# Graph attention layer on one core: the first slot of each message row weighed on ScalarE and added on GpSimd, and unread rows of sums left out of the scatter

## Chip, core and metric

The kernel runs on one core of one Trainium2 chip. The metric is the device time of one execution in microseconds.

## The reference

The inputs are 3125 nodes with 256 features and 103125 edges, every edge used in both directions. After a layer norm, three branches are added to x: a typed graph attention layer, a linear attention mix and, on their sum, a mixture of experts. Only the graph attention bears on this change, and of it the sums for one direction:

```python
att = einsum('ehd,ed->eh', k, q.sum(axis=1)) / SQRT_DK      # 4 heads
att = seg_softmax(att, col, n)                              # over a node's edges
res = (v * att[:, :, None]).reshape(-1, H * DK)             # 4 x 56 features
res = concatenate([res, e0], axis=1)                        # 32 more, not weighed
agg = segment_sum(res, col, num_segments=n) + segment_sum(res_i, row, num_segments=n)
```

## The kernel before, in words

The edges are sorted by node and packed into slots: a row holds W = 4 slots, all of one node, and a tile has 128 rows; there are T1 = 226 tiles. `prepare` makes the lists, `pass_one` gathers keys and values, sums the first direction, and writes for each slot a message of 260 floats (4 attention scores, 224 values, 32 features of the edge's time) to the DRAM tensor `messages`. `pass_two` reads these messages, turns the scores into weights and sums the second direction. `finish` and `experts` come after it. Only `pass_two` (L1714) changes.

`pass_two` works in sets of SET = 4 tiles, 57 sets, with MSGS = 4 buffers for a set's messages. Each engine has its own program with a queue of its own, written out in the order in which it runs, and waits on semaphores:

- ScalarE issues the loads of the messages three sets ahead (`load`, L1792: a set is 2080 KB), turns the scores of a set into weights (`weights`, L1801 and L1803, Exp), and copies the sums of each tile from PSUM to one of OUTS = 4 buffers (`take_out`, L1808). That copy waits for the sums (`s_agg`) and for the scatter that used the buffer four tiles before (`s_st`).
- VectorE finds the maxima of each node's scores (`row_maxima`, L1829; scans forward and backward, L1838 and L1844; `scores`, L1851 and L1853), and for each tile makes a 128x128 one-hot matrix of the row's node (L1857) and multiplies the values of all four slots with their weights (`weigh`, L1861, 128x896). One-hot matrices have two buffers.
- TensorE turns the maxima (L1890, L1896) and sums each tile's rows by node: the one-hot matrix as weights, and the four slots one after the other into one PSUM bank (`add_up`, L1905 for the last slot with five columns more, L1907 for the other three). An f32 matmul is two instructions of weight load and two of matmul in the trace.
- GpSimd scatters the 128 rows of sums of a tile, 265 floats each, into `part_rows` in DRAM (L1782), by the list `spot`. In a tile only the first rows belong to nodes; `spot` sends the others to 512 spare rows at the end of `part_rows`, past row DIRS * KROWS - 1, which are never read. The part below that row was zeroed in `prepare`.

The order between engines is held by `s_pay` (a tile is weighed), `s_agg` (summed), `s_ev` (copied) and `s_st` (scattered). TensorE may be four tiles ahead of `take_out` (SUMS = 4). What each engine does for a tile is in the lines

```python
nc.vector.tensor_tensor(v, v, bc(m[:, :, 0:HEADS], 3, DK), ALU.mult).then_inc(s_pay, 1)   # L1861
for j in range(W - 1):
    mm = nc.tensor.matmul(psA[t % SUMS][:, 0:MSG], oh[t % 2][:, :], msg[q % MSGS][:, i, j, :], start=False, stop=j == W - 2)
nc.scalar.copy(wout[t % OUTS][:, :], psA[t % SUMS][:, 0:PAYW]).then_inc(s_ev, 1)           # L1808
```

Of the kernel before, what the change touches and what calls it, by code (L numbers as in the profile page):

```python
# [11 lines left out]
ALU = mybir.AluOpType  # L12
# [3 lines left out]
P = 128  # L16
# [15 lines left out]
DIRS = 2  # L32
PAIR = DIRS * HI
W = 4
T1 = 226
# [98 lines left out]
def wait(eng, sem, value):  # L134

    if not isinstance(value, int) or value > 0:
        eng.wait_ge(sem, value)
# [1570 lines left out]
MSGS = 4  # L1708
SUMS = 4
OUTS = 4  # L1710
SOON = 4


def pass_two(nc, dr, kp, sem):  # L1714
# [5 lines left out]
    with ExitStack() as ctx:  # L1720
        def ring(name, count, shape, dt=F32):
            return [ctx.enter_context(nc.sbuf_tensor(f"{name}_b{u}", shape, dt)) for u in range(count)]
# [5 lines left out]
        msg = [v[:, :, 0:W * MSG].rearrange("p t (s c) -> p t s c", s=W) for v in wide]  # L1728
        mi = [v[:, :, W * MSG:W * MSG + HEADS + 1] for v in wide]
        flag = ring("flag", 1, [SH, SETS, 2, P])[0]  # L1730
        oh = ring("oh", 2, [P, P])
        rm = ring("rm", 2, [P, SET, HEADS])
        fwd = ring("fwd", 2, [SH, P])
        top = ring("top", 2, [SH, P])
# [15 lines left out]
        s_mi = sem("s_mi")  # L1750
        s_isl = sem("s_isl")
        s_w = sem("s_w")
        s_pay = sem("s_pay")
        s_agg = sem("s_agg")
        s_ev = sem("s_ev")
        s_st = [sem(f"s_st{u}") for u in range(OUTS)]
# [1 line left out]

        def tiles(q):
            return range(q * SET, min(T1, q * SET + SET))  # L1760

        def count(q):
            return len(tiles(q))
# [12 lines left out]

        @block.gpsimd
        def _(pool):
            for t in range(T1):
                u = t % OUTS  # L1780
                pool.wait_ge(s_ev, t + 1)
                pool.indirect_dma_start(out=part_d, out_offset=bass.IndirectOffsetOnAxis(ap=spot[:, t:t + 1], axis=0),  # L1782
                                        in_=wout[u][:, :], in_offset=None).then_inc(s_st[u], 16)
            for u in range(OUTS):
                pool.wait_ge(s_st[u], 16 * len(range(u, T1, OUTS)))

        @block.scalar
        def _(act):
            def load(q):
                u, n = q % MSGS, count(q)  # L1790
                wait(act, s_agg, (q - MSGS + 1) * SET)
                act.dma_start(wide[u][:, 0:n, 0:W * MSG],  # L1792
                              msg_d[q * SET * P * W:(q * SET + n) * P * W, :].rearrange("(t p s) c -> p t (s c)", p=P, s=W)).then_inc(s_msg[u], 16)

            for q in range(2):
                load(q)

            def weights(q):
                u, n = q % 2, count(q)
                wait(act, s_agg, (q - MSGS + 1) * SET)  # L1800
                nc.scalar.copy(mi[q % MSGS][:, 0:n, HEADS], isl[:, 1, q * SET:q * SET + n]).then_inc(s_isl, 1)  # L1801
                act.wait_ge(s_z, q + 1)
                nc.scalar.activation(msg[q % MSGS][:, 0:n, :, 0:HEADS], z[u][:, 0:n, :, :], ACT.Exp, scale=SCALE).then_inc(s_w, 1)  # L1803

            def take_out(t):
                act.wait_ge(s_agg, t + 1)
                wait(act, s_st[t % OUTS], 16 * (t // OUTS))
                nc.scalar.copy(wout[t % OUTS][:, :], psA[t % SUMS][:, 0:PAYW]).then_inc(s_ev, 1)  # L1808

            load(2)  # L1810
            weights(0)
            for q in range(SETS):
                if q + 3 < SETS:
                    load(q + 3)
                ts = tiles(q)
                for t in ts[:-1]:
                    take_out(t)
                if q + 1 < SETS:
                    weights(q + 1)
                take_out(ts[-1])  # L1820

        @block.vector
        def _(dve):
            link = Chain(dve, s_dve)

            def row_maxima(q):
                n = count(q)
                dve.wait_ge(s_msg[q % MSGS], 16 * (q // MSGS + 1))
                nc.vector.tensor_reduce(rm[q % 2][:, 0:n, :], msg[q % MSGS][:, 0:n, :, 0:HEADS].rearrange("p t s h -> p t h s"), AX.X, ALU.max).then_inc(s_rm, 1)  # L1829

            def forward(q):
                n = count(q) * HEADS
                if q == 0:
                    dve.wait_ge(s_soon, 16 * SET)
                if q == SOON:
                    dve.wait_ge(s_flag, 16 * (SET + T1 % SET))
                dve.wait_ge(s_rmT, q + 1)
                return link.post(nc.vector.tensor_tensor_scan(fwd[q % 2][0:n, :], flag[0:n, q, 0, :], top_ps[q % 2][0:n, 0:P], -BIG, ALU.min, ALU.max))  # L1838

            def backward(q, have_fwd):  # L1840
                n = count(q) * HEADS
                link.until(have_fwd)
                wait(dve, s_m, q - 1)
                nc.vector.tensor_tensor_scan(top[q % 2][0:n, ::-1], flag[0:n, q, 1, ::-1], fwd[q % 2][0:n, ::-1], -BIG, ALU.min, ALU.max).then_inc(s_top, 1)  # L1844

            def scores(q):
                u, n = q % 2, count(q)
                m = m_ps[u][:, 0:n * HEADS].rearrange("p (t h) -> p t h", h=HEADS)
                dve.wait_ge(s_m, q + 1)
                wait(dve, s_w, q - 1)  # L1850
                nc.vector.tensor_tensor(z[u][:, 0:n, :, :], msg[q % MSGS][:, 0:n, :, 0:HEADS], bc(m, 2, W), ALU.subtract).then_inc(s_z, 1)  # L1851
                wait(dve, s_agg, (q - MSGS + 1) * SET)
                nc.vector.tensor_tensor(mi[q % MSGS][:, 0:n, 0:HEADS], m, bc(isl[:, 1, q * SET:q * SET + n], 2, HEADS), ALU.mult).then_inc(s_mi, 1)  # L1853

            def weigh(q, t):
                wait(dve, s_agg, t - 1)
                nc.vector.tensor_scalar(oh[t % 2][:, :], iota[:, 0:P], rloc[:, 1, t:t + 1], None, ALU.is_equal)  # L1857
                dve.wait_ge(s_w, q + 1)
                m = msg[q % MSGS][:, t - q * SET, :, :]
                v = m[:, :, HEADS:HEADS + VW].rearrange("p s (h d) -> p s h d", h=HEADS)  # L1860
                nc.vector.tensor_tensor(v, v, bc(m[:, :, 0:HEADS], 3, DK), ALU.mult).then_inc(s_pay, 1)  # L1861

            row_maxima(0)
            backward(0, forward(0))
            scores(0)
            for q in range(SETS):
                ts = tiles(q)
                more = q + 1 < SETS
                if more:
                    row_maxima(q + 1)  # L1870
                weigh(q, ts[0])
                if more:
                    have_fwd = forward(q + 1)
                weigh(q, ts[1])
                if more:
                    backward(q + 1, have_fwd)
                for t in ts[2:3]:
                    weigh(q, t)
                if more:
                    scores(q + 1)  # L1880
                for t in ts[3:]:
                    weigh(q, t)

        @block.tensor
        def _(pe):
            def turn(q):
                n = count(q) * HEADS
                pe.wait_ge(s_rm, q + 1)
                wait(pe, s_top, q - 1)
                nc.tensor.transpose(top_ps[q % 2][0:n, 0:P], rm[q % 2][:, 0:count(q), :].rearrange("p t h -> p (t h)"), ident[:, :]).then_inc(s_rmT, 1)  # L1890

            def turn_back(q):
                n = count(q) * HEADS
                pe.wait_ge(s_top, q + 1)
                wait(pe, s_mi, q - 1)
                nc.tensor.transpose(m_ps[q % 2][:, 0:n], top[q % 2][0:n, :], ident[0:n, 0:n]).then_inc(s_m, 1)  # L1896

            def add_up(q, t):
                i = t - q * SET
                if i == 0:  # L1900
                    pe.wait_ge(s_mi, q + 1)
                    pe.wait_ge(s_isl, q + 1)
                pe.wait_ge(s_pay, t + 1)
                wait(pe, s_ev, t - SUMS + 1)
                nc.tensor.matmul(psA[t % SUMS][:, 0:PAYW], oh[t % 2][:, :], wide[q % MSGS][:, i, (W - 1) * MSG:W * MSG + HEADS + 1], start=True, stop=False)  # L1905
                for j in range(W - 1):
                    mm = nc.tensor.matmul(psA[t % SUMS][:, 0:MSG], oh[t % 2][:, :], msg[q % MSGS][:, i, j, :], start=False, stop=j == W - 2)  # L1907
                mm.then_inc(s_agg, 1)

            turn(0)  # L1910
            turn_back(0)
            for q in range(SETS):
                ts = tiles(q)
                more = q + 1 < SETS
                if more:
                    turn(q + 1)
                for t in ts[:2]:
                    add_up(q, t)
                if more:
                    turn_back(q + 1)  # L1920
                for t in ts[2:]:
                    add_up(q, t)
# [891 lines left out]
```

## Time and profile before

| what | value |
|---|---|
| median of 3 runs | 5770.07 us (5759.08 to 5781.29) |
| profiled execution | 5773.85 us |
| its span | 5772.0 us, mean granted TensorE clock 0.692 |
| busy over the span | TensorE 59%, VectorE 61%, ScalarE 35%, GpSimd 58% |
| second pass, first to last scatter | 4602.6 to 5069.8 us |
| DMA in it (4600 to 5070 us) | 143.63 MB, 306 GB/s |

The span runs from the first to the last instruction of the profiled execution. Busy shares over the whole span mix five stages with different limits, so the second pass is read by itself: from windows of 50 us, from the groups of its instructions by line, and from the waits, where a line says which engine stood still, for whom, how long in total and how often. GpSimd's scatter is a DMA_INDIRECT, of which the row shows what GpSimd does for it and not the transfer.

### The profile page before, as it was taken

Reading aid. Unit: us, or ns where it says so; the run is one execution under the profiler, and the core shown is the slowest. Engines: PE = TensorE matmul, PEld = TensorE weight load, DVE = VectorE, ACT = ScalarE, POOL = GpSimd, SP = SyncE. Lnnn points to the kernel's source line nnn. Section 1 sums busy time; section 2 is a strip of 40 time slices with the busy share of each in tenths; the row PEclk is TensorE's granted clock in tenths of the full one; section 3 lists DMA queues with packets and bytes.
Section 4 is the critical chain, followed back from the end, with each engine's and each line's share of the span. In section 5 each row is a group of like instructions: output and inputs, shape, how many; then the busy total and the mean of one; then the engine's idle time right before and its main releaser. Section 6 shows DMA issues by size and latency. Waiting matters only on the chain. (4 is left out here: it accounts for less than half of the span.)

```text
span 5772.0 us, 64371 instructions
## 1 busy us (share of the span) xinstructions
PE 3415.6 (59%) x18356; PEld 2339.6 (41%) x18356; DVE 3535.5 (61%) x7860; ACT 2040.3 (35%) x4414; POOL 3346.5 (58%) x3131
## 2 busy tenths in 40 slices
PE   6544555665657555545555554555554599956695
PEld 4322332332324333333333333333333377744594
DVE  7563444444457766767676776677666677767524
ACT  8422222222211444444444444444444322202232
POOL 0375666666621776777677776677676565523352
PEclk9655665655568666676667666666666699977597
DMA  5344665655222666555565555555556689937585
GB/s 147 119 131 122 172 167 158 182 161 158 73 59 75 189 194 175 166 168 177 172 195 168 164 168 164 164 164 166 163 166 161 180 310 324 325 91 247 165 247 184
DMA packets 585993, 992.92 MB, mean 172 GB/s; under 512 B 140696, under 2 KB 381017, under 8 KB 585630
## 3 DMA queue, kind: packets, MB, share of 16 engines
q0 software_dynamic: 151824, 411.87, 23.7%
q1 hardware_dynamic: 333844, 325.84, 20.7%
q10 hardware_dynamic: 99977, 251.09, 12.7%
q8 instruction: 155, 2.54, 0.2%
q14 instruction: 193, 1.57, 0.1%
HBM read 612.82 MB, written 375.69 MB: 171 GB/s over the span
## 5 line engine op out<-in xcount | busy, mean ns | idle before, releaser
L633 POOL DMA_INDIRECT records<-stage,pos x806 | 892.2, 1107 | 701.8 <-DVE stage L903 465.5
L1530 POOL DMA_INDIRECT messages<-stg_a,rec_a x904 | 947.6, 1048 | 485.3 <-issue 264.0
L1522 POOL DMA_INDIRECT kv_a<-kvq_rows,rec_a x904 | 949.6, 1050 | 431.6 <-issue 308.3
L1680 PE MATMUL psA_a<-pay_a,oh_a 128*128 128x260 f32 (+1 forms) x1808 | 818.8, 630 | 0.6 <-ACT wout_a L1551 0.6
L1673 PE MATMUL small_a<-ident,top_a 5*128 5x5 f32 x226 | 57.0, 252 | 1240.4 <-DVE top_a L1651 837.6
L1680 PEld LDWEIGHTS psA_a<-pay_a,oh_a 128*128 128x128 f32 x1808 | 539.3, 312 | 130.8 <-issue 1.3
L889 DVE TENSOR_TENSOR pick<-psO,oh 128x357 f32<-128x357 f32 x248 | 113.1, 498 | 769.3 <-remote 612.7
L683 ACT ACTIVATE rings<-psE 128x512 bf16<-128x512 f32 x496 | 232.5, 516 | 929.8 <-remote 710.6
L1673 PEld LDWEIGHTS small_a<-ident,top_a 5*128 5x128 f32 x226 | 37.2, 165 | 1283.6 <-DVE top_a L1651 857.4
L1650 DVE TENSOR_TENSOR_SCAN fwd_a<-flag_a,small_a 4x128 f32<-4x128 f32 x226 | 91.2, 403 | 723.2 <-remote 710.4
L1782 POOL DMA_INDIRECT part_rows<-wout_b,spot x226 | 268.9, 1190 | 233.5 <-ACT wout_b L1808 202.7
L1158 PE MATMUL psE<-notyet,identb 128*128 128x512 bf16 x496 | 206.0, 480 | 295.2 <-ACT rings L683 175.3
L1551 ACT COPY wout_a<-psA_a 128x265 f32<-128x265 f32 x226 | 86.1, 381 | 777.3 <-DMA types<-in_node_type_dram 452.1
L1907 PE MATMUL psA_b<-msg_b,oh_b 128*128 128x260 f32 x1356 | 337.3, 384 | 0.0
L1181 PE MATMUL psO<-oh,rings 128*128 128x51 bf16 x1612 | 215.9, 211 | 128.1 <-issue 127.9
L1571 ACT ACT_TABLE_LOAD x225 | 288.7, 1283 | 4.0
L1546 ACT ACT_TABLE_LOAD x225 | 288.7, 1283 | 4.0
L1907 PEld LDWEIGHTS psA_b<-msg_b,oh_b 128*128 128x128 f32 x1356 | 259.0, 191 | 43.4
L1622 DVE TENSOR_TENSOR prod_a<-kv_a,q1s_a 128x896 f32<-128x896 f32 x226 | 247.6, 1096 | 24.2 <-DVE q1s_a L1619 0.5
L1861 DVE TENSOR_TENSOR msg_b<-msg_b 128x896 f32<-128x896 f32 x226 | 246.4, 1090 | 12.9 <-ACT msg_b L1803 12.3
L1179 PE MATMUL psO<-ilo,rings 64*128 64x51 bf16 x1612 | 182.9, 205 | 114.4 <-issue 114.2
L1624 DVE TENSOR_REDUCE att_a<-prod_a 128x16 f32<-128x896 f32 x226 | 245.4, 1086 | 7.7
(502 smaller groups left out, 8605.1 us busy)
## 6 DMA issues: line engine op xcount, KB each, us to landing
messages<-zimg ACTq DMA_DIRECT2D x56, 2080.0 KB
msg_b<-messages ACTq DMA_DIRECT2D x56, 2080.0 KB
win_a<-kvq_rows SPq DMA_DIRECT2D x226, 236.0 KB
WA<-in_L_ffn_w_dram SPq DMA_DIRECT2D x66, 512.0 KB
part_rows<-wout_a SPq DMA_DIRECT2D x226, 132.5 KB
rings<-lo_keys SPq DMA_DIRECT2D x124, 208.0 KB
kv_a<-kvq_rows,rec_a POOLq DMA_INDIRECT x904
messages<-stg_a,rec_a POOLq DMA_INDIRECT x904
```

The costliest lines, as they stand in the source:

```text
L633: pool.indirect_dma_start(out=rec_d, out_offset=bass.IndirectOffsetOnAxis(ap=pos1[:, t:t + 1], axis=0), in_=stage[:, t, :], in_offset=None ...
L683: nc.scalar.activation(same[g % 2][:, d, b, :].rearrange("p b e -> p (b e)"), psE[d][:, 0:(b.stop - b.start) * P], ACT.Relu).then_inc(s_sa ...
L1522: pool.indirect_dma_start(out=kv[u][:, j, :], out_offset=None, in_=kvq_d, in_offset=bass.IndirectOffsetOnAxis(ap=at[:, j, 4:5], axis=0)).t ...
L1530: pool.indirect_dma_start(out=msg_d, out_offset=bass.IndirectOffsetOnAxis(ap=at[:, j, 5:6], axis=0), in_=stg[t % 4][:, j, :], in_offset=No ...
L1546: nc.scalar.activation(pay[t % 2][:, :, 0:HEADS], z[t % 2][:, :, :], ACT.Exp, scale=SCALE).then_inc(s_w, 1)
L1571: nc.scalar.activation(stg[t % 4][:, :, HEADS:HEADS + TD], fr[t % 3][:, :, 2, :], ACT.Sin, scale=turn)
L1622: have_prod = link.post(nc.vector.tensor_tensor(prod[:, :, :, :], k[:, :, 0:VW].rearrange("p s (h d) -> p s h d", h=HEADS), bc(q[:, :, :], ...
L1624: nc.vector.tensor_reduce(att1[:, :, :], prod[:, :, :, :], AX.X, ALU.add).then_inc(s_att1, 1)
L1680: mm = nc.tensor.matmul(psA[:, 0:n], oh[t % 2][:, :], pay[t % 2][:, j, 0:n], start=j == 0, stop=j == W - 1)
L1782: pool.indirect_dma_start(out=part_d, out_offset=bass.IndirectOffsetOnAxis(ap=spot[:, t:t + 1], axis=0), in_=wout[u][:, :], in_offset=None ...
L1861: nc.vector.tensor_tensor(v, v, bc(m[:, :, 0:HEADS], 3, DK), ALU.mult).then_inc(s_pay, 1)
L1907: mm = nc.tensor.matmul(psA[t % SUMS][:, 0:MSG], oh[t % 2][:, :], msg[q % MSGS][:, i, j, :], start=False, stop=j == W - 2)
```

## The change

ScalarE multiplies the four heads of a row's first slot (index 0) with their weights, in four activations of 56 elements (`weigh_first`). VectorE multiplies the other three slots. When both are done for a tile, GpSimd adds the first slot (all 260 columns) to the second (`add_first`), in place. TensorE sums slot 3, then 2, then 1, and waits ahead of the last for the add (`s_two`). ScalarE and GpSimd do their new work two tiles ahead of `take_out` and the scatter of a tile. In ScalarE's queue `weights` of the next set moves one `take_out` forward. One-hot matrices get four buffers. The scatter gets a bound, so that rows whose place is past DIRS * KROWS - 1 are left out without an error.

```diff
+HOTS = 4
-        oh = ring("oh", 2, [P, P])
+        oh = ring("oh", HOTS, [P, P])
+        def slot(t, j):
+            return msg[t // SET % MSGS][:, t % SET, j, :]
         def _(pool):
+            def add_first(t):
+                pool.wait_ge(s_first, t + 1)
+                pool.wait_ge(s_pay, t + 1)
+                nc.gpsimd.tensor_tensor(slot(t, 1), slot(t, 1), slot(t, 0), ALU.add).then_inc(s_two, 1)
+            add_first(0)
+            add_first(1)
             for t in range(T1):
                 u = t % OUTS
+                if t + 2 < T1:
+                    add_first(t + 2)
                 pool.wait_ge(s_ev, t + 1)
                 pool.indirect_dma_start(out=part_d, out_offset=bass.IndirectOffsetOnAxis(ap=spot[:, t:t + 1], axis=0),
-                                        in_=wout[u][:, :], in_offset=None).then_inc(s_st[u], 16)
+                                        in_=wout[u][:, :], in_offset=None,
+                                        bounds_check=DIRS * KROWS - 1, oob_is_err=False).then_inc(s_st[u], 16)
...
+            def weigh_first(t):
+                act.wait_ge(s_w, t // SET + 1)
+                v = slot(t, 0)
+                for h in range(HEADS):
+                    at = slice(HEADS + h * DK, HEADS + (h + 1) * DK)
+                    last = nc.scalar.activation(v[:, at], v[:, at], ACT.Copy, scale=v[:, h:h + 1])
+                last.then_inc(s_first, 1)
...
+            weigh_first(0)
+            weigh_first(1)
             for q in range(SETS):
                 if q + 3 < SETS:
                     load(q + 3)
                 ts = tiles(q)
-                for t in ts[:-1]:
+                for t in ts:
+                    if t == ts[-2] and q + 1 < SETS:
+                        weights(q + 1)
+                    if t + 2 < T1:
+                        weigh_first(t + 2)
                     take_out(t)
-                if q + 1 < SETS:
-                    weights(q + 1)
-                take_out(ts[-1])
...
-                wait(dve, s_agg, t - 1)
-                nc.vector.tensor_scalar(oh[t % 2][:, :], iota[:, 0:P], rloc[:, 1, t:t + 1], None, ALU.is_equal)
+                wait(dve, s_agg, t - HOTS + 1)
+                nc.vector.tensor_scalar(oh[t % HOTS][:, :], iota[:, 0:P], rloc[:, 1, t:t + 1], None, ALU.is_equal)
                 dve.wait_ge(s_w, q + 1)
-                m = msg[q % MSGS][:, t - q * SET, :, :]
+                m = msg[q % MSGS][:, t - q * SET, 1:W, :]
...
-                for j in range(W - 1):
-                    mm = nc.tensor.matmul(psA[t % SUMS][:, 0:MSG], oh[t % 2][:, :], msg[q % MSGS][:, i, j, :], start=False, stop=j == W - 2)
+                for j in range(W - 2, 0, -1):
+                    if j == 1:
+                        pe.wait_ge(s_two, t + 1)
+                    mm = nc.tensor.matmul(psA[t % SUMS][:, 0:MSG], oh[t % HOTS][:, :], msg[q % MSGS][:, i, j, :], start=False, stop=j == 1)
                 mm.then_inc(s_agg, 1)
```

GpSimd's queue at the start of the second pass, as the difference of the two orders (`msg_b` is a set's messages, `wout_b` the copied sums, `part_rows` the place of the sums in DRAM):

```order
-L1777 UNCONDITIONAL_BRANCH
-L1782 DMA part_rows<-wout_b,spot 7680x265 x226
-L1720 UNCONDITIONAL_BRANCH
+L1783 UNCONDITIONAL_BRANCH
+L1788 TENSOR_TENSOR msg_b<-msg_b 128x260 x3
+L1797 DMA part_rows<-wout_b,spot 7680x265
+L1788 TENSOR_TENSOR msg_b<-msg_b 128x260
+L1797 DMA part_rows<-wout_b,spot 7680x265
```

The 226 scatters that stood one behind the other now have an add ahead of each, three ahead of the first.

ScalarE's queue in one set of four tiles in the middle of the pass, before:

```order
L1792 DMA msg_b<-messages 128x4x1040
L1808 COPY wout_b<-psA_b 128x265 x3
L1801 COPY msg_b<-isl 128x4
L1803 ACTIVATE msg_b<-z_b 128x4x4x4
L1808 COPY wout_b<-psA_b 128x265
```

And the same set now:

```order
L1808 DMA msg_b<-messages 128x4x1040
L1826 ACTIVATE msg_b<-msg_b 128x56 x4
L1832 COPY wout_b<-psA_b 128x265
L1826 ACTIVATE msg_b<-msg_b 128x56 x4
L1832 COPY wout_b<-psA_b 128x265
L1817 COPY msg_b<-isl 128x4
L1819 ACTIVATE msg_b<-z_b 128x4x4x4
L1826 ACTIVATE msg_b<-msg_b 128x56 x4
L1832 COPY wout_b<-psA_b 128x265
L1826 ACTIVATE msg_b<-msg_b 128x56 x4
L1832 COPY wout_b<-psA_b 128x265
```

Each copy out of PSUM has four activations ahead of it, and the Exp of the next set (now L1819) stands behind the second copy of the set, where it stood behind the third.

## Rows read from the trace of the kernel before

**Rows 1.** The scatter's line: count, duration in ns, first and last start in us.
```profile
L1782 POOL DMA_INDIRECT part_rows<-wout_b,spot x226: 954/961/1893, 4602.6 to 5069.8; - x113
```

**Rows 2.** Stretches: length, busy us and count by engine, TensorE clock, DMA share, GB/s.
```profile
4650.00:4700.00 50.00, 48.65 (x215) 38.23 (x214) 39.82 (x83) 11.07 (x37) 33.00 (x24) 1.00 0.92 322
...
4900.00:4950.00 50.00, 46.99 (x207) 36.76 (x205) 38.11 (x79) 10.64 (x36) 29.64 (x25) 1.00 0.95 329
```

**Rows 3.** Timeline of TensorE, one tile and the next: start us, us, what.
```profile
4800.73 0.69 PE L1905 MATMUL psA_b<-msg_b,oh_b 128*128 128x265 f32 x2 [0.24 <-DVE msg_b L1861]
...
4802.57 0.61 PE L1905 MATMUL psA_b<-msg_b,oh_b 128*128 128x265 f32 x2
...
4802.79 1.29 PEld L1907 LDWEIGHTS psA_b<-msg_b,oh_b 128*128 128x128 f32 x6
```

**Rows 4.** Waits from 4600 to 5070 us: who for whom, total us, times, longest.
```profile
ACT wout_b L1808 <- DMA part_rows<-wout_b,spot: 274.5, 146, 5.4
POOL part_rows L1782 <- ACT wout_b L1808: 202.7, 132, 34.2
...
DVE oh_b L1857 <- PE psA_b L1907: 26.3, 75, 1.9
```

**Rows 5.** DMA queues from 4600 to 5070 us: packets, MB, share of 16 engines.
```profile
q10 hardware_dynamic: 27845, 112.29, 71.6%
q0 software_dynamic: 10752, 30.41, 16.5%
```

**Rows 6.** The page's groups: count, busy us, mean ns, idle before.
```profile
L633 POOL DMA_INDIRECT records<-stage,pos x806 | 892.2, 1107 | 701.8 <-DVE stage L903 465.5
L1530 POOL DMA_INDIRECT messages<-stg_a,rec_a x904 | 947.6, 1048 | 485.3 <-issue 264.0
...
L1782 POOL DMA_INDIRECT part_rows<-wout_b,spot x226 | 268.9, 1190 | 233.5 <-ACT wout_b L1808 202.7
...
L1861 DVE TENSOR_TENSOR msg_b<-msg_b 128x896 f32<-128x896 f32 x226 | 246.4, 1090 | 12.9 <-ACT msg_b L1803 12.3
```

**Rows 7.** Timeline of VectorE and GpSimd in the second pass.
```profile
4655.93 1.07 DVE L1861 TENSOR_TENSOR msg_b<-msg_b 128x896 f32<-128x896 f32 x1
4655.98 1.86 POOL L1782 DMA_INDIRECT part_rows<-wout_b,spot  x1 [0.80 <-ACT wout_b L1808]
...
4660.07 1.08 DVE L1861 TENSOR_TENSOR msg_b<-msg_b 128x896 f32<-128x896 f32 x1
4660.15 1.84 POOL L1782 DMA_INDIRECT part_rows<-wout_b,spot  x1 [0.31 <-ACT wout_b L1808]
...
4662.28 1.13 DVE L1861 TENSOR_TENSOR msg_b<-msg_b 128x896 f32<-128x896 f32 x1 [0.27 <-ACT msg_b L1803]
4662.29 0.96 POOL L1782 DMA_INDIRECT part_rows<-wout_b,spot  x1 [0.30 <-ACT wout_b L1808]
```

**Rows 8.** Nearest rows for the new work: groups of the first stages, and ScalarE's timeline.
```profile
L608 POOL IOTA low<- 128x128 int32 x2 | 0.4, 224 | 0.4 <-POOLq L2804 0.4
L609 POOL IOTA rings<- 128x256 int32 x1 | 0.3, 331 | 0.0
...
L1645 DVE TENSOR_TENSOR prod_a<-kv_a,ctrA_a 128x672 f32<-128x672 f32 x56 | 47.8, 854 | 1.9
...
3003.17 0.29 ACT L1572 ACTIVATE stg_a<-fr_a 128x128 f32<-128x128 f32 x1
3003.37 0.29 ACT L1574 ACTIVATE kv_a<-fr_a 128x128 f32<-128x128 f32 x1
```

**Rows 9.** TensorE's clock: two stretches, and weight loads at the lower level.
```profile
4342.00:4356.00 14.00, 7.25 (x33) 4.66 (x32) 13.59 (x33) 10.66 (x21) 10.95 (x11) 0.99 0.63 182
5338.00:5454.00 116.00, 61.15 (x272) 55.79 (x273) 71.31 (x163) 24.92 (x58) 32.88 (x30) 0.50 0.48 155
...
4598.86 2.51 PEld L1907 LDWEIGHTS psA_b<-msg_b,oh_b 128*128 128x128 f32 x6
```

More of the change, by code:

```diff
@@ L1752, in pass_two @@
         s_w = sem("s_w")
+        s_first = sem("s_first")
         s_pay = sem("s_pay")
+        s_two = sem("s_two")
         s_agg = sem("s_agg")
@@ L1904, in add_up @@
                 wait(pe, s_ev, t - SUMS + 1)
-                nc.tensor.matmul(psA[t % SUMS][:, 0:PAYW], oh[t % 2][:, :], wide[q % MSGS][:, i, (W - 1) * MSG:W * MSG + HEADS + 1], start=True, stop=False)
-                for j in range(W - 1):
-                    mm = nc.tensor.matmul(psA[t % SUMS][:, 0:MSG], oh[t % 2][:, :], msg[q % MSGS][:, i, j, :], start=False, stop=j == W - 2)
+                nc.tensor.matmul(psA[t % SUMS][:, 0:PAYW], oh[t % HOTS][:, :], wide[q % MSGS][:, i, (W - 1) * MSG:W * MSG + HEADS + 1], start=True, stop=False)
+                for j in range(W - 2, 0, -1):
+                    if j == 1:
+                        pe.wait_ge(s_two, t + 1)
+                    mm = nc.tensor.matmul(psA[t % SUMS][:, 0:MSG], oh[t % HOTS][:, :], msg[q % MSGS][:, i, j, :], start=False, stop=j == 1)
                 mm.then_inc(s_agg, 1)
```

## The prediction

> **What bounds the kernel now.** I first read the page for the size of the second pass, then the stretches of 50 us inside it, then its groups of instructions, the waits, and last a few microseconds in order of time. The second pass lies between the first scatter at 4602.6 and the last at 5069.8 us: 226 scatters, 225 steps in 467.2 us, so 2.08 us for a tile of 128 rows of sums [rows 1]. The rest of the kernel, 5772 us long, is not touched. In the stretches TensorE is busy 47 to 49 of 50 us at a granted clock of 1.00, and the 16 DMA engines 92 to 95% [rows 2]. Two resources are thus nearly full at the same time. VectorE has 39.8 us of 50, ScalarE 11, GpSimd 30 to 33.
>
> TensorE's tile is 1.84 us where two tiles follow each other (4800.73 to 4802.57): two weight-and-matmul instructions for the wide slot and six for the other three, the six spaced 1.29 / 6 = 0.215 us [rows 3]. The two small transposes of a set of four tiles bring it to about 2.0.
>
> The waits say that this is not all. ScalarE's copy out of PSUM stood 274.5 us for a scatter to land (146 times); GpSimd stood 202.7 us for ScalarE [rows 4]. Scatters land late because the loads of the messages fill the DMA engines: in the stretch from 4600 to 5070 the load queue takes 71.6% of them and the scatters' queue 16.5% [rows 5]. With four PSUM and four output buffers this costs TensorE little.
>
> Now GpSimd, which the change loads. A scatter takes 0.96 us in the median, but 1.19 in the mean [rows 1, 6]. The timeline shows why [rows 7]. The scatter of 4655.98 began 0.05 us after a weighing of VectorE (L1861, both inputs in SBUF); the weighing ended at 4657.00 and the scatter at 4657.84, so 0.84 us later. At 4660.15 it is the same: the weighing ended at 4661.15 and the scatter at 4661.99. The scatter that began with the weighing, at 4662.29, took 0.96. So a scatter has a short first piece, about 0.13 us, which is held while such a weighing runs, and 0.83 us that are not held. The mean hold is 1.19 - 0.96 = 0.23 us. Between two scatters 0.30 us pass at least.
>
> The page SBUF — State Buffer of the Trainium skill, section "Who interferes with whom", states that a VectorE instruction with two SBUF inputs and a GpSimd instruction that reads SBUF exclude each other for the whole instruction, and that the one that comes second waits. The trace agrees for the scatter, as just shown; that VectorE is held in its turn no row here shows.
>
> **The change part by part.** All per tile of about 2.08 us.
> - TensorE loses one matmul of four: two instructions of 0.215, so 0.43 us. 1.84 becomes 1.41, with the transposes about 1.56. If nothing else bound, 226 x (2.08 - 1.56) would give back 117 us.
> - VectorE's weighing shrinks from 896 to 672 elements: 1.090 becomes the 0.854 of the 128x672 product in the first pass [rows 6, 8]. Its 39.8 / 50 of 2.08, so 1.65 us, becomes 1.42.
> - ScalarE gets four copies of 56 elements with a scale. In the first pass two activations of 128 elements start 0.20 us apart [rows 8]; 56 elements should take less, so 0.15 to 0.20 each, 0.6 to 0.8 for a tile. With today's 11 / 50 of 2.08 (0.46 us) it is at 1.1 to 1.3, under every other engine. I cost it at nothing; its cover is the 0.8 us that are left of 2.08, and it works two tiles ahead. No table is loaded, as Exp and Copy alternate today without one.
> - The loads stay: 71.6% of 470 us over 226 tiles is 1.49 us. The scatters' 16.5% is 0.34 us for a tile and should shrink to about 12%: 3125 nodes plus one piece a tile make 3351 rows that are read, of 28928. DMA is then at 1.5 to 1.6 us, and scatters land early. The 274.5 us of waiting for a landing go, but ScalarE was not the bound.
> - The deeper ring of one-hot matrices (4 in place of 2) takes VectorE's wait for TensorE away, 26.3 us in all today [rows 4]; I take nothing for it, since the weighings are paced by the transposes.
> - GpSimd gets an add of 128x260 from two SBUF inputs. The trace has no such row. Nearest are its iotas: 128 elements 0.224 us, 256 elements 0.331 [rows 8], so 0.84 ns an element over a start of 0.12. One stream gives 0.12 + 0.22 = 0.33 us, the lower end; three streams one after the other (two read, one written) 0.77, the upper. I take the two read streams, 0.55, as a read is what the scatter was held for. The page GPSIMD Engine Reference of the Trainium skill, section 3.1, gives 4497 ns for a two-input add of 2048 elements; in proportion that is 0.57 us, as an estimate, and the sum below would move by 5 us.
> - The scatter with bounds: its 0.83 us may stay, as the list of 128 is still gone through, or fall with the skipped rows to 0.83 x 0.12 = 0.10. No row shows one. Scatters of 24, 1040 and 1060 bytes a row all take about the same [rows 6], so the time belongs to the list and not to the bytes; I take it as unchanged. Both ends stay for the range.
> - Holds. The scatter pays 0.23 today. Now two instructions that read SBUF stand in GpSimd's row, and both can meet the weighing: 0.46 if each is held as the scatter is now, 0.85 if a whole weighing falls on them each tile. I take 0.56, nearer to the row. The high end is what comes if VectorE is held by the add in its turn, starts when the add ends, and so stands right in front of the scatter that follows.
>
> Sum for GpSimd: 0.96 + 0.30 + 0.55 + 0.56 = 2.37 us a tile. Its queue alternates add (t+2), scatter (t), so a late sum also delays the adds, and behind these stands TensorE, whose third matmul now waits for them; ScalarE and VectorE follow. 2.37 is above TensorE's 1.56, VectorE's 1.42 (1.97 if every add holds it), ScalarE's and DMA's: GpSimd sets the pace. 226 x (2.37 - 2.08) = 66 us **slower**. The profiled execution is 5773.85 us and the median of the runs 5770.07, so 3.8 lower: 5770.07 + 66 = 5836 us.
>
> **The rivals.**
> - *Skipped rows cost GpSimd nothing* (chance 0.29, faster). For it: 88% of the rows go, and writing them is the only work one can see in 0.83 us. Against it: the rows' size never mattered. The scatter is 0.13 + 0.10, GpSimd's tile 0.23 + 0.30 + 0.55 + 0.56 = 1.64, and the next bound is VectorE with the adds in its way, between 1.56 and 1.97; at 1.85, 226 x (1.85 - 2.08) = -52: 5718 us. It decides from the point where GpSimd's tile is under 2.08, so a scatter under 0.67 us.
> - *Adds slip between the weighings* (0.14, no change). An add of 0.40 and holds of 0.38 give 2.04: 5770 less 9, so 5761. For it: the row at 4662.29, where the scatter was not held; the engines fall into a fixed pattern with the tiles, and it could be a kind one.
> - *TensorE's clock falls* (0.07, much slower). With 1.56 us of work in 2.37 its busy share would be 66%. At 5338 to 5454 us the clock was 0.50 with TensorE 53% busy; at 4342 to 4356 it was 0.99 with 52% [rows 9]. At the lower level six weight loads took 2.51 us in place of 1.29, so 0.42 each [rows 9, 3], and a tile 6 x 0.42 + 0.3 = 2.8: 226 x 0.72 = 163 us, 5933 us. The gaps inside a tile are under a microsecond, so I hold it unlikely.
>
> The rule of the SBUF page taken at its hardest (each add waits for a weighing and each weighing for an add) is the high end of the holds, 0.85: 2.66 us a tile, 5901 us; it is inside the forecast's case.
>
> **How the numbers follow.** The forecast's case has 0.50. A measurement of this kernel can tell about 0.5%, so 29 us. The forecast and the falling clock are slower (0.57), the slipping adds within (0.14), the cheap skip faster (0.29). The range goes from 5700, a little under the cheap skip, to 5930, just under the clock's case and over the SBUF page's; it leaves out TensorE-bound 5653 at one end and the clock at the other. Within the likeliest case alone it would be 5790 to 5910.
>
> **What would show it.** Right: GpSimd's scatter still 0.96 us in the median, its add about 0.55, GpSimd busy over 85% in the pass, TensorE's last matmul waiting for the add (L1788), the pass about 535 us, DMA share under 0.85. VectorE's weighings longer than 0.9 us, or gaps before them, would show the hold on its side. Wrong: scatters under 0.67 us, or a TensorE still over 90% busy at clock 1.00 with a shorter pass.

## The result and the profile after

The changed kernel is slower: 5906.69 us in the median of 9 runs (5890.71 to 5922.6), against 5759.82 us of 10 runs of the kernel before (5743.39 to 5781.29). The ratio is 1.0252, with a 95% interval from 1.0233 to 1.027. The profiled execution has a span of 5918.5 us, 146.5 over the span before.

Nearly all of it lies in the second pass. This is the group of the scatter, with its first and last start, as in [rows 1]:

```profile
L1797 POOL DMA_INDIRECT part_rows<-wout_b,spot x226: 972/1002/3107, 4605.0 to 5212.1; - x113
...
L1788 POOL TENSOR_TENSOR msg_b<-msg_b x226: 727/776/2982, 4599.5 to 5208.6; 128x260 f32<-128x260 f32 x113
```

225 steps in 607.1 us are 2.70 us a tile, against 2.08. The pass is 140 us longer, and that is the loss. The add, the second row, is 0.78 us in the median, and the scatter 1.00.

The groups of the pass with their means (count, busy us, mean ns, idle before):

```profile
L1797 POOL DMA_INDIRECT part_rows<-wout_b,spot x226 | 308.8, 1367 | 41.4 <-issue 36.6 <-ACT wout_b L1832 4.9
...
L1788 POOL TENSOR_TENSOR msg_b<-msg_b 128x260 f32<-128x260 f32 x226 | 260.1, 1151 | 32.6 <-DVE msg_b L1888 31.3
L1826 ACT ACTIVATE msg_b<-msg_b 128x56 f32<-128x56 f32 x892 | 231.3, 332 | 3.8
L1888 DVE TENSOR_TENSOR msg_b<-msg_b 128x672 f32<-128x672 f32 x225 | 219.7, 976 | 2.8 <-ACT msg_b L1819 2.8
```

Means stand 0.37 us over medians on both GpSimd rows, and 0.13 on VectorE's weighing (0.84 in the median). GpSimd has next to no idle time ahead of either. Two stretches of 50 us, to be read beside [rows 2]:

```profile
4700.00:4750.00 50.00, 32.55 (x120) 18.92 (x118) 30.39 (x59) 26.94 (x104) 46.91 (x38) 1.00 0.57 209
...
4900.00:4950.00 50.00, 31.41 (x118) 18.83 (x117) 30.19 (x59) 25.30 (x98) 45.78 (x36) 1.00 0.53 189
```

The full engine is now GpSimd, 46 to 47 us of 50; the gaps between an add and the scatter behind it (0.16 to 0.17 us, once a tile) fill the rest. TensorE, which had 47 to 49, is at 31 to 33 with its clock still at 1.00, and DMA fell from 0.92 and 0.95 to between 0.53 and 0.57. The waits from 4600 to 5250 us (who for whom, total us, times, longest), as in [rows 4]:

```profile
PEld psA_b L1936 <- POOL msg_b L1788: 287.4, 223, 3.9
ACT wout_b L1832 <- PE psA_b L1936: 238.8, 169, 12.2
...
DVE z_b L1878 <- PE m_ps_b L1923: 149.7, 56, 4.8
...
ACT wout_b L1832 <- DMA part_rows<-wout_b,spot: 54.4, 54, 4.6
```

They run in one direction: TensorE waits for GpSimd's add, ScalarE and VectorE wait for TensorE, and the wait for landings is small. Why the adds take more than 0.77 us is read from one set of four tiles, VectorE and GpSimd in order of time:

```profile
4865.01 0.77 POOL L1788 TENSOR_TENSOR msg_b<-msg_b 128x260 f32<-128x260 f32 x1
4865.03 0.85 DVE L1884 TENSOR_SCALAR oh_b<-iota,rloc 128x128 f32<-128x128 f32 x1
...
4865.80 0.85 DVE L1888 TENSOR_TENSOR msg_b<-msg_b 128x672 f32<-128x672 f32 x1
...
4865.95 1.56 POOL L1797 DMA_INDIRECT part_rows<-wout_b,spot  x1 [0.17 <-issue]
...
4866.94 1.39 DVE L1888 TENSOR_TENSOR msg_b<-msg_b 128x672 f32<-128x672 f32 x1
...
4867.52 1.39 POOL L1788 TENSOR_TENSOR msg_b<-msg_b 128x260 f32<-128x260 f32 x1
...
4869.07 1.00 POOL L1797 DMA_INDIRECT part_rows<-wout_b,spot  x1 [0.16 <-issue]
...
4870.08 1.72 POOL L1788 TENSOR_TENSOR msg_b<-msg_b 128x260 f32<-128x260 f32 x1
...
4870.33 0.84 DVE L1888 TENSOR_TENSOR msg_b<-msg_b 128x672 f32<-128x672 f32 x1
4871.10 0.98 DVE L1871 TENSOR_TENSOR_SCAN top_b<-flag_b,fwd_b 16x128 f32<-16x128 f32 x1
...
4871.97 1.94 POOL L1797 DMA_INDIRECT part_rows<-wout_b,spot  x1 [0.16 <-issue]
...
4873.90 0.77 POOL L1788 TENSOR_TENSOR msg_b<-msg_b 128x260 f32<-128x260 f32 x1
...
4875.84 0.76 POOL L1788 TENSOR_TENSOR msg_b<-msg_b 128x260 f32<-128x260 f32 x1
```

- The add of 4865.01 goes unhindered. The one-hot matrix that starts 0.02 us after it takes 0.85 in place of 0.25: VectorE is held to the add's end at 4865.78.
- So VectorE's weighing starts right then, at 4865.80, just ahead of the scatter of 4865.95, which ends 0.86 us after the weighing and takes 1.56 in place of 1.00.
- The add of 4870.08 meets a weighing that starts 0.25 us after it and ends at 4871.17. The weighing takes its usual 0.84; the add takes 1.72 and ends at 4871.80. The backward scan of 4871.10, both inputs in SBUF, takes 0.98 in place of 0.41.

The set repeats at 4875.84: 10.83 us for four tiles. GpSimd's row in it is 0.77 + 1.39 + 1.72 + 0.77 = 4.65 of adds, 1.56 + 1.00 + 1.94 + 1.00 = 5.50 of scatters, and 0.68 of gaps (the scatter of 1.00 between the last two adds is at 4874.84 and not shown). Without holds it would be 4 x 0.77 + 4 x 1.00 + 0.68 = 7.8, under 2 us a tile.

### The profile page after: what moved, and what is told of

Read it like the earlier page. It is cut to its first block and busy times, and to the rows that moved or that the text cites. A ratio compares the mean times of both kernels' runs of the same rounds, so it can differ in the third digit from the quotient of the medians.

```text
span 5918.5 us, 65049 instructions
## 1 busy us (share of the span) xinstructions
PE 3374.3 (57%) x17904; PEld 2229.5 (38%) x17904; DVE 3554.1 (60%) x7860; ACT 2265.9 (38%) x5318; POOL 3625.1 (61%) x3357
## 5 line engine op out<-in xcount | busy, mean ns | idle before, releaser
L1680 PE MATMUL psA_a<-pay_a,oh_a 128*128 128x260 f32 (+1 forms) x1808 | 805.2, 621 | 0.6 <-ACT wout_a L1551 0.6
L1936 PE MATMUL psA_b<-msg_b,oh_b 128*128 128x260 f32 x904 | 296.1, 411 | 196.9 <-POOL msg_b L1788 196.9
L1797 POOL DMA_INDIRECT part_rows<-wout_b,spot x226 | 308.8, 1367 | 41.4 <-issue 36.6
L1788 POOL TENSOR_TENSOR msg_b<-msg_b 128x260 f32<-128x260 f32 x226 | 260.1, 1151 | 32.6 <-DVE msg_b L1888 31.3
L1936 PEld LDWEIGHTS psA_b<-msg_b,oh_b 128*128 128x128 f32 x904 | 154.9, 191 | 303.3 <-POOL msg_b L1788 287.4
L1562 ACT COPY q1s_a<-ctrB_a 128x96 f32<-128x96 f32 x226 | 53.8, 238 | 546.2 <-remote 370.0
```

Of the source, the lines that this page charges most:

```text
L1680: mm = nc.tensor.matmul(psA[:, 0:n], oh[t % 2][:, :], pay[t % 2][:, j, 0:n], start=j == 0, stop=j == W - 1)
L1788: nc.gpsimd.tensor_tensor(slot(t, 1), slot(t, 1), slot(t, 0), ALU.add).then_inc(s_two, 1)
L1936: mm = nc.tensor.matmul(psA[t % SUMS][:, 0:MSG], oh[t % HOTS][:, :], msg[q % MSGS][:, i, j, :], start=False, stop=j == 1)
```

## The experiments

The theory was: GpSimd sets the pace with add and scatter, and a quarter of its time is holds, in which one of GpSimd and VectorE waits for the other's use of SBUF. The rivals: the bounded scatter is dear; ScalarE's new work or the chain of waits through four engines is. In the diffs most unchanged lines are left out. Ratios are to the kernel before, on the same chip. The pass is the time from the first to the last start of the scatter.

| kernel | ratio (95%) | pass, us | per tile |
|---|---|---|---|
| e1_bounds_only | 0.9967 (0.9949 to 0.9986) | 459.6 | 2.04 |
| e2_add_no_bounds | 1.0216 (1.0194 to 1.0238) | 605.3 | 2.69 |
| e3_four_slots | 0.9943 (0.9924 to 0.9962) | 443.4 | 1.97 |
| e4_vector_adds | 0.9903 (0.9883 to 0.9924) | 430.8 | 1.91 |
| e5_psum_weights | 0.9981 (0.9961 to 1.0001) | 447.0 | 1.99 |
| e6_half_add | 1.012 (1.0075 to 1.0164) | 550.3 | 2.45 |
| e7_alternate | 0.9932 (0.991 to 0.9955) | 428.3 | 1.90 |
| e8_no_weighing | 0.9979 (0.9958 to 1.0) | 458.3 | 2.04 |
| e9_vector_adds_outs5 | 0.9867 (0.985 to 0.9885) | 407.6 | 1.81 |
| e10_alternate_outs5 | 0.9846 (0.9829 to 0.9862) | 394.7 | 1.75 |
| e11_psum_alternate_outs5 | 0.9876 (0.9859 to 0.9892) | 397.7 | 1.77 |

### The parts one by one

**e1, the bound alone**, on the kernel before:

```diff
-                                        in_=wout[u][:, :], in_offset=None).then_inc(s_st[u], 16)
+                                        in_=wout[u][:, :], in_offset=None,
+                                        bounds_check=DIRS * KROWS - 1, oob_is_err=False).then_inc(s_st[u], 16)
```

> The kernel before with one edit: the scatter of the sums has the bound, so unread rows are left out. Theory (the time comes from GpSimd's adds and from the shared way into SBUF, not from the scatter): the scatter's row stays at 0.96 to 1.00 us in the median, DMA's share falls from 94% to about 80%, ScalarE's 274 us of waiting for landings all but go, TensorE with four matmuls at 2.0 us a tile sets the pace, so 0 to 20 us faster than before (ratio 0.997 to 1.000). Rival (the bounded scatter is what is dear): slower than before, by up to 140 us, with scatters over 1.3 us.

Measured 0.9967, so this part by itself gains a little. DMA's share in the stretches is 0.76, and ScalarE's wait for landings falls from 274.5 to 52.6 us. The scatter is not shorter, its least time is 0.98 us where it was 0.95:

```profile
L1782 POOL DMA_INDIRECT part_rows<-wout_b,spot x226: 982/1342/1834, 4599.4 to 5059.0; - x113
```

Its median rose to 1.34, where 0.96 to 1.00 was expected: in its timeline three scatters of four meet a weighing. That TensorE's steadier pace is the reason is my guess, and no run tests it. GpSimd, 31 us of 50 busy, had time for that.

**e2, the bound taken out of the changed kernel** (the same diff the other way round).

> The changed kernel with the bound taken out, so all 128 rows of a tile are scattered again. Theory: GpSimd's tile loses only the 0.04 us by which the bounded scatter is longer, 2.66 in place of 2.70, so 5895 to 5905 us, ratio to before 1.023 to 1.025; DMA has room at this pace. Rival (the bounded scatter is dear): near the kernel before, ratio under 1.01.

Measured 1.0216, 5913.23 us, a little under the expected 1.023, and a pass of 605.3 us against 607.1. Without the bound the scatter is 0.984 in the median and 1.36 in the mean:

```profile
L1797 POOL DMA_INDIRECT part_rows<-wout_b,spot x226: 963/984/3177, 4603.5 to 5208.8; - x113
```

The bounded scatter is not what costs: in the whole change it is worth 0.02 us of GpSimd's time a tile, and 1.8 us of the pass. What it saves in DMA is of no use there, since DMA has time to spare (0.69 to 0.70 without the bound) once GpSimd sets the pace.

**e3, no add**: TensorE sums four slots again, with ScalarE still weighing the first.

```diff
-            add_first(0)
-            add_first(1)
-                if t + 2 < T1:
-                    add_first(t + 2)
-                for j in range(W - 2, 0, -1):
-                    if j == 1:
-                        pe.wait_ge(s_two, t + 1)
+                for j in range(W - 2, -1, -1):
+                    if j == 0:
+                        pe.wait_ge(s_first, t + 1)
```

> The changed kernel without the add: ScalarE weighs the first slot, VectorE the other three, TensorE sums all four slots, waiting for ScalarE ahead of the last. Bound and ring of four one-hot matrices as in the changed kernel. Theory: GpSimd has its scatter alone and TensorE's four matmuls set the pace at 2.0 us a tile, pass about 452 us, 5745 us, ratio 0.997. Rival (ScalarE's new activations and their place in its queue are what costs, 1.04 us for four): slower than before, 2.2 us a tile or more, ratio over 1.005.

Measured 0.9943, a little better than expected. ScalarE's activations start 0.24 us apart (0.33 us each, four in 1.04 us), longer than I had estimated, and still cost nothing. So the rival of ScalarE's new work falls, and with it any account in which the deeper ring or the moved Exp costs time: all of that is in this kernel.

**e4, the add on VectorE.** `add_first` is gone from GpSimd's queue, as in e3, and TensorE sums three slots and waits for the add, as in the changed kernel.

```diff
                 nc.vector.tensor_tensor(v, v, bc(m[:, :, 0:HEADS], 3, DK), ALU.mult).then_inc(s_pay, 1)
+                dve.wait_ge(s_first, t + 1)
+                dve.wait_ge(s_pay, t + 1)
+                nc.vector.tensor_tensor(slot(t, 1), slot(t, 1), slot(t, 0), ALU.add).then_inc(s_two, 1)
```

> The changed kernel with the add of the first slot on VectorE, behind the weighing of the same tile, in place of GpSimd. TensorE sums three slots. Theory: VectorE 1.42 plus about 0.37 for the add makes 1.79 us a tile, over TensorE's 1.56; pass 226 x 1.79 = 405 us, 5700 us, ratio 0.989 to 0.992. Rival (TensorE's wait in the middle of a tile's sum and the in-order queues cost by themselves, whoever adds): over 2.0 us a tile, ratio 1.00 or more.

Measured 0.9903, though at 1.91 us a tile and not the expected 1.79; the changed kernel has 2.70. TensorE's wait in the middle of a tile stays as it is, and so does the wait for ScalarE's part; GpSimd is out of that chain, so e4 by itself doesn't separate GpSimd's time from the one hand-over fewer. e5 and e8 do. The add is shorter on VectorE, too:

```profile
L1882 DVE TENSOR_TENSOR msg_b<-msg_b x226: 428/430/483, 4590.8 to 5020.9; 128x260 f32<-128x260 f32 x113
```

### Length of the add, and the holds

**e5, no second SBUF input.** The weights are written a second time, to a free part of two PSUM banks, and the weighing reads them there.

```diff
+        mw = [v[:, P:P + SET * W * HEADS].rearrange("p (t s h) -> p t s h", s=W, h=HEADS) for v in top_ps]
-                nc.scalar.activation(msg[q % MSGS][:, 0:n, :, 0:HEADS], z[u][:, 0:n, :, :], ACT.Exp, scale=SCALE).then_inc(s_w, 1)
+                nc.scalar.activation(msg[q % MSGS][:, 0:n, :, 0:HEADS], z[u][:, 0:n, :, :], ACT.Exp, scale=SCALE)
+                nc.scalar.activation(mw[q % 2][:, 0:n, :, :], z[u][:, 0:n, :, :], ACT.Exp, scale=SCALE).then_inc(s_w, 1)
-                nc.vector.tensor_tensor(v, v, bc(m[:, :, 0:HEADS], 3, DK), ALU.mult).then_inc(s_pay, 1)
+                nc.vector.tensor_tensor(v, v, bc(mw[q % 2][:, t - q * SET, 1:W, :], 3, DK), ALU.mult).then_inc(s_pay, 1)
```

> The changed kernel with the weights written a second time, into PSUM (one more Exp of 128x64 a set on ScalarE), and VectorE's weighing reads them there, so it has one input in SBUF and not two. The adds stay on GpSimd. Theory (the two-input weighing and GpSimd's reads shut each other out): GpSimd's adds fall from 1.15 us in the mean to about 0.8 and its scatters from 1.37 to about 1.05, a tile is 0.8 + 1.05 + 0.18 = 2.05 to 2.15 us in place of 2.70, so 5760 to 5785 us, ratio 0.997 to 1.003. Rival (the time is the chain of waits through four engines, or GpSimd's own work): within 0.5% of the changed kernel, ratio 1.02 or more.

Measured 0.9981, with all adds still on GpSimd. The groups of its pass:

```profile
L1798 POOL DMA_INDIRECT part_rows<-wout_b,spot x226 | 226.8, 1004 | 44.4 <-issue 29.5 <-DVE msg_b L1890 11.6 <-ACT wout_b L1834 3.4
L1890 DVE TENSOR_TENSOR msg_b<-msg_b,top_ps_b 128x672 f32<-128x672 f32 x226 | 189.5, 838 | 1.2 <-ACT top_ps_b L1821 1.2
L1789 POOL TENSOR_TENSOR msg_b<-msg_b 128x260 f32<-128x260 f32 x226 | 176.1, 779 | 34.5 <-DVE msg_b L1890 32.7 <-ACT msg_b L1828 0.5
L1886 DVE TENSOR_SCALAR oh_b<-iota,rloc 128x128 f32<-128x128 f32 x226 | 158.6, 702 | 0.0
```

The means of scatter and add are now their free lengths, 1.00 and 0.78, and the weighing is 0.838. In its timeline a weighing and an add run together, neither longer than alone:

```profile
4864.51 0.84 DVE L1890 TENSOR_TENSOR msg_b<-msg_b,top_ps_b 128x672 f32<-128x672 f32 x1
4864.53 0.77 POOL L1789 TENSOR_TENSOR msg_b<-msg_b 128x260 f32<-128x260 f32 x1
```

This shows the holds, and it leaves no room for the chain of waits: the same instructions on the same engines in the same order, one operand moved out of SBUF (and one more Exp a set on ScalarE), and 160 of 607 us go. What is left of them is the one-hot matrix, 0.70 us in the mean where it is 0.25 free: its inputs stay in SBUF, and the adds hold it. VectorE can afford that.

**e8, no weighing on VectorE** (slots 1 to 3 are summed unweighed; that part is left out):

```diff
-                nc.vector.tensor_scalar(oh[t % HOTS][:, :], iota[:, 0:P], rloc[:, 1, t:t + 1], None, ALU.is_equal)
                 dve.wait_ge(s_w, q + 1)
-                m = msg[q % MSGS][:, t - q * SET, 1:W, :]
-                v = m[:, :, HEADS:HEADS + VW].rearrange("p s (h d) -> p s h d", h=HEADS)
-                nc.vector.tensor_tensor(v, v, bc(m[:, :, 0:HEADS], 3, DK), ALU.mult).then_inc(s_pay, 1)
+                nc.vector.tensor_scalar(oh[t % HOTS][:, :], iota[:, 0:P], rloc[:, 1, t:t + 1], None, ALU.is_equal).then_inc(s_pay, 1)
```

> The changed kernel without VectorE's weighing: slots 1 to 3 are summed unweighed (that part of the computation is left out). VectorE still makes the one-hot matrices. Theory: with no weighing to meet, GpSimd's add is 0.77, its scatter 1.00, the gaps 0.18, and only the scans and the one-hot matrices meet them: 1.95 to 2.1 us a tile, 5745 to 5775 us, ratio 0.994 to 1.000. It gives the price of GpSimd's work alone. Rival (GpSimd's own work is 2.4 us or more and the holds are small): ratio 1.01 or more.

Measured 0.9979: 2.04 us a tile, an add of 0.777 and a scatter of 1.040 in the mean:

```profile
L1797 POOL DMA_INDIRECT part_rows<-wout_b,spot x226 | 235.0, 1040 | 44.0 <-DVE oh_b L1885 22.5 <-issue 18.4 <-ACT wout_b L1832 3.1
L1788 POOL TENSOR_TENSOR msg_b<-msg_b 128x260 f32<-128x260 f32 x226 | 175.5, 777 | 37.7 <-DVE oh_b L1885 36.3
```

Taking the weighing away altogether gives no more than moving its operand, so it was the clash and not the time of VectorE. And it gives the price of GpSimd's own work: with next to no holds it is still 2.0 us a tile, close to the 2.08 of the kernel before. There was next to nothing to win with all adds on GpSimd.

**e6, half the add.** GpSimd adds 130 of 260 columns; the other half of the first slot is left out of the sums.

```diff
-                nc.gpsimd.tensor_tensor(slot(t, 1), slot(t, 1), slot(t, 0), ALU.add).then_inc(s_two, 1)
+                nc.gpsimd.tensor_tensor(slot(t, 1)[:, 0:130], slot(t, 1)[:, 0:130], slot(t, 0)[:, 0:130], ALU.add).then_inc(s_two, 1)
```

> The changed kernel with GpSimd adding only 130 of the 260 columns of the first slot (the other half of the first slot is left out of the sums). Theory (GpSimd sets the pace, so every microsecond of its work is on the path): the add falls from 0.77 to about 0.44 us, 0.33 a tile, 75 us in all, if the holds stay: 5830 us, ratio 1.012. Rival (a chain of waits that has the add in it only once for two or four tiles): 40 us less or under, ratio 1.018 or more.

Measured 1.012, the expected ratio, but the pass is 57 us shorter and not 75. The add is 0.50 in the median, 0.28 less (130 columns, so 2.1 ns each). The mean of the add fell by 0.12 only (1.034 against 1.151) and that of the scatter by 0.22 (1.148 against 1.367): when the row of one engine changes, so does the pattern of the clashes. In three of four sets of this kernel one add takes 2.7 us:

```profile
4807.64 2.70 POOL L1788 TENSOR_TENSOR msg_b<-msg_b 128x130 f32<-128x130 f32 x1
...
4809.18 0.84 DVE L1888 TENSOR_TENSOR msg_b<-msg_b 128x672 f32<-128x672 f32 x1
```

Between 4807.72 and 4810.02 VectorE has two one-hot matrices, two weighings and a scan with no pause, all of their usual length, and the add ends 0.32 us after the last of them. So a hold can be longer than one VectorE instruction. TensorE's clock was at 0.90 and 0.93 in the stretches from 4700 and 4900 us, where the changed kernel has 1.00; what that adds to this pass is not known.

### A version that beats both

**e7, VectorE adds in every second tile**, TensorE sums four slots in the others. GpSimd's `add_first` is gone here too.

```diff
+                if t % 2 == 1:
+                    dve.wait_ge(s_first, t + 1)
+                    dve.wait_ge(s_pay, t + 1)
+                    nc.vector.tensor_tensor(slot(t, 1), slot(t, 1), slot(t, 0), ALU.add).then_inc(s_two, 1)
...
+                end = 1 if t % 2 == 1 else 0
+                for j in range(W - 2, end - 1, -1):
+                    if j == end:
+                        if end:
+                            pe.wait_ge(s_two, t // 2 + 1)
+                        else:
+                            pe.wait_ge(s_first, t + 1)
```

> As with the adds on VectorE, but only in every second tile; in the others TensorE sums four slots. TensorE's mean tile is (2.0 + 1.56) / 2 = 1.78 us, VectorE's 1.91 less half of 0.43, 1.70. Theory: about 1.80 us a tile against the 1.91 of the kernel with all adds on VectorE, 25 us less, ratio to before 0.985 to 0.988. Rival (DMA, at 0.88 of its time there, or the waits through the engines bound it): no better than 0.990.

A miss: 0.9932, not better than e4, and 1.90 us a tile where 1.80 was expected. Neither VectorE (39 of 50 us) nor DMA (0.82 to 0.84) was full, and TensorE (47 to 48 of 50) was nearly so. What stood out is ScalarE, here in the source view of the scatter (who waited for it):

```profile
  ACT wout_b L1823: 108.8, 68
```

ScalarE's copy stands until the scatter of four tiles before has landed, and the four activations for a later tile are queued behind that copy.

**e9**, on e4, and **e10**, on e7, have one more buffer for the copied sums; one of the four one-hot matrices is given up for its room in SBUF:

```diff
-OUTS = 4
-HOTS = 4
+OUTS = 5
+HOTS = 3
```

> The kernel with all adds on VectorE, with five buffers for the copied sums in place of four and three one-hot matrices in place of four (SBUF has no room for more). There ScalarE stood 87 us for scatters to land, 1.7 us at a time, and its four activations for a later tile stand behind that copy. Theory (landings in a ring of four hold ScalarE, and through it VectorE): most of the 87 us go and the tile falls from 1.91 to about 1.80, ratio to before 0.984 to 0.988. Rival (VectorE at 0.88 of its time is the bound): no change, 0.990.

> The kernel with adds on VectorE in every second tile, with the same five and three buffers. Theory (landings): the tile falls from 1.90 to 1.80 us, TensorE's bound, ratio to before 0.987 to 0.989 (it was 0.993). Rival (landings are not what holds it): 0.992 or more.

Measured 0.9867, as expected, and 0.9846, better than expected (1.75 us a tile where I took 1.80 for TensorE's bound). The waits for landings fell from 99 to 16 us (e4 to e9) and from 109 to 31 (e7 to e10), and the passes by 23 and 34 us. In e9 VectorE is at 47 of 50 us. In e10 TensorE is full and DMA nearly so:

```profile
4800.00:4850.00 50.00, 50.00 (x226) 39.93 (x225) 43.73 (x112) 43.02 (x164) 31.32 (x31) 1.00 0.92 330
4950.00:5000.00 50.00, 50.00 (x225) 39.95 (x224) 43.63 (x111) 40.01 (x162) 40.50 (x31) 1.00 0.92 335
```

**e11** lets GpSimd add, in every second tile, with the weights in PSUM (e5), the rings of e10 and TensorE's sums as in e7:

```diff
-            add_first(0)
             add_first(1)
-                if t + 2 < T1:
+                if t % 2 == 1 and t + 2 < T1:
                     add_first(t + 2)
```

> Adds on GpSimd in every second tile only, TensorE sums four slots in the others, the weights for VectorE's weighing lie in PSUM, five and three buffers. Theory (GpSimd's own work is 1.96 us a tile with all adds and no holds): GpSimd has 1.00 + 0.18 + 0.77 / 2 = 1.57, VectorE 1.42 and some wait for adds, so TensorE's 1.78 sets the pace: 1.80 us a tile, ratio 0.987 to 0.989, as with VectorE's adds in every second tile. Rival (any add on GpSimd costs through the shared way in, as it holds the one-hot matrices): 1.9 us or more, ratio over 0.991.

Measured 0.9876, as expected, 1.77 us a tile. An add on GpSimd does little harm when it is only half as often and its clash with the weighing is gone. Whether it is worth its place no run says: none has five buffers and no add at all, and e10, which adds on VectorE, is no slower. The fastest kernel is e10, 5755.03 us beside 5843.75 for the kernel before on that chip.

## Why the prediction was right, and where its sizes were off

The direction, the bound and the mechanism came as forecast: GpSimd sets the pace, the holds are part of its tile, the adds are what TensorE waits for, the clock stays at 1.00, DMA has time to spare. The size did not: 66 us were forecast for the pass, and 140 came, more than twice as much. The 5906.69 us lie in the stated range near its upper end of 5930, and over the 5901 that the prediction gave for the hardest holds. That end had been placed just under the case of the falling clock, which did not come, so it is in part luck that the range held. The four terms of GpSimd's tile, forecast and measured:

| term | forecast | measured |
|---|---|---|
| scatter, free | 0.96 | 1.00 |
| gaps | 0.30 | 0.17 |
| add, free | 0.55 | 0.78 |
| holds | 0.56 | 0.75 |
| sum | 2.37 | 2.70 |

- **The add** is the worst term. The trace of before gave 0.33 to 0.77, and I chose the middle, two read streams. It came out at the upper end, which I had worked out as three streams, but not by that make-up: three streams would be 2.5 ns a column over a start of 0.12 us, and e6 gives 2.1 ns a column over a start of 0.78 - 260 x 0.0021 = 0.23 us. The estimate in proportion from the Trainium skill's price (GPSIMD Engine Reference, section 3.1), 0.57 us, was off by 0.21 us. The slope agrees with that page of the Trainium skill: its 4497 ns for 2048 elements are 2.2 ns an element. The proportion leaves out the start.
- **The holds**: 0.37 for each of two instructions, not 0.28 (the scatter of before had 0.23), and so near the high end of 0.85. The reason written beside that end is what happened: an add holds VectorE, VectorE starts when the add ends, and stands in front of the scatter that follows. The rows at 4865 us show it, and e5 and e8 take it away. Holds go in both directions here: VectorE's backward scan takes 0.98 for 0.41 and the one-hot matrix 0.85 for 0.25. The forecast kept this for the upper part of the range when it was the ordinary case. The trace of before has no add and no weighing that was held (1.07 to 1.14 us in all 226), but it does have what looks like a small hold of VectorE, which the prediction passed over: a one-hot matrix of 0.39 us that ends with the scatter of 4660.15 [rows 7], at 4662.0.

```profile
4661.62 0.39 DVE L1857 TENSOR_SCALAR oh_b<-iota,rloc 128x128 f32<-128x128 f32 x1 [0.29 <-PE psA_b L1907]
```

The rule of the Trainium skill (SBUF — State Buffer, section "Who interferes with whom"), that the two exclude each other, agrees with the rows of the weighing and the scan. That the one that comes second waits does not come out by the starts that the trace shows: the add of 4870.08 started 0.25 us ahead of the weighing and was the one that waited, and in e6 an add waited through two weighings.

- **The gaps** were taken from two scatters in a row, 0.30 us. Between an add and a scatter it is 0.17. This error ran the other way and hid 0.13 us a tile, 29 us in all, of what the add and the holds were short.
- **The scatter with its bound** was taken as unchanged, against the rival that skipped rows cost GpSimd nothing. Right: 1.00 for 0.96. That rival was wrong by its mechanism, see below.
- **ScalarE** was costed at nothing. Its work is 1.04 + 0.46 = 1.5 us a tile and not 1.1 to 1.3, and it stayed hidden (e3).
- **TensorE's and DMA's savings** were real in part: e1 and e3 collect DMA's, e4, e9 and e10 some of TensorE's too, 36 to 73 us of the pass where 117 were reckoned if nothing else bound. In the changed kernel no one could use them.
- **The waits for landings**, 274.5 us before, I set aside as no bound. For the changed kernel that held (54.4 us, the last row of the waits above). For the kernels that leave GpSimd out of the sums it did not: e9 and e10 gain 23 and 34 us from one buffer.

## What to carry to other kernels

Before work goes to GpSimd, add up its own queue per tile, scatters with their gaps included; here it was 1.26 us free and 0.23 of holds in a tile of 2.08, so an add of 0.78 filled the tile before any clash. Then look for VectorE instructions that take two inputs from SBUF beside GpSimd instructions that read it: here they held each other in both directions, and in the fixed order of the two queues the clashes settled into a pattern that came back every four tiles. Moving the weighing's second operand to PSUM ended them for the weighing, while the one-hot matrix stayed held. And when two resources are both over 90%, relieving them pays only if the relief is not billed to a third that is at two thirds.

## What the runs showed of the hardware

**Rows that a scatter leaves out still make packets.** The page's queue of the scatters and gathers, before and after, and the same queue in the changed kernel's pass (4650 to 5180 us):

```profile
q0 software_dynamic: 151824, 411.87, 23.7%
q0 software_dynamic: 151824, 384.84, 22.1%
...
q0 software_dynamic: 9381, 3.35, 2.6%
```

The number of packets is the same to the last, and 27 MB are gone; at 1060 bytes a row these are 25500 of the 28928 rows, 88%. In the second pass the queue takes 2.6% of the DMA engines' time against 16.5%, and 3.4% in e1, whose pace is that of the kernel before. A row left out thus still takes part in the packets and is nearly free to transfer, and GpSimd's time for it stays: 0.98 us at the least for a list with 88% left out, 0.95 for a full one.

**One hold belongs to an add that the trace starts later.** The weighing of 4866.94 took 1.39 us, 0.55 more than free, while the only GpSimd instruction shown beside its first half was the last piece of a scatter. The add that the trace starts at 4867.52 follows, and the weighing ends 0.58 us ahead of that add's end. One weighing in four is so, with the bound and without (e2). e6, with half the add, has the same place:

```profile
4804.06 1.57 POOL L1797 DMA_INDIRECT part_rows<-wout_b,spot  x1 [0.17 <-issue]
...
4805.04 1.12 DVE L1888 TENSOR_TENSOR msg_b<-msg_b 128x672 f32<-128x672 f32 x1
...
4805.63 0.84 POOL L1788 TENSOR_TENSOR msg_b<-msg_b 128x130 f32<-128x130 f32 x1
```

The scatter is as long as there, the add has half the columns, and the hold of the weighing is half, 0.28 us. At 2.1 ns a column 260 columns are 0.55 us and 130 are 0.27, so the hold is the length of an add without its start, and the scatter is not its cause. Why the weighing waits for an add that starts after it by the trace stays open. It would fit if a part of GpSimd began the add before the trace shows its start, but no run tests that.
